# Dividing the attention output in 32x32 blocks on VectorE instead of turning it on TensorE

### What does this kernel compute?

```python
attn = jnp.einsum('blhd,bmhd->bhlm', q, k) / scale
p = jax.nn.softmax(attn, axis=-1)
o = jnp.einsum('bhlm,bmhd->blhd', p, v).reshape(B, L, D)
return o @ Wo.T
```

### What does the change do?

`pvps` is no longer copied. For each pair of heads VectorE turns the bank in 32x32 blocks straight into `oT` (one instruction of 512 columns): within each block of 32 rows a head's 32 values and 32 tokens change places, so tokens stand on the partitions and the sum is a column. It takes the reciprocal of 16 columns, multiplies into `on` (256 columns) and turns that back in 32x32 blocks into the first of the two columns' halves of `oT`, called `o`. The multiplication writes the two heads j side by side, and `values` assigns the heads to rows in the matching order. This is done in slot 1 for pair 1 and in slot 5 for pair 0, of the sequence that has just been through stage B2. `oh` is copied from `o` in SBUF; `ol` is subtracted from `o`, on GpSimd in layer 0 and on VectorE in layer 1. The uses T1a, T1b and T2 of the work banks go, and the output projection waits for `ol` itself.

```diff
@@ bank_uses
-        if g == 1 and L["C"] is not None:
-            uses += ["T1a", "T1b"]
-        if g == 2 and L["C"] is not None:
-            uses.append("T2")
@@ tiles
-        on = sb("on", [P, TC, H, DH], F32)
+        on = sb("on", [P, FC, T], F32)
+        o = oT[:, :, :].rearrange("p (a b) t -> p a b t", a=2)[:, :, 0, :]
-        rsum = sb("rsum", [P, TC, H], F32)
+        rsum = sb("rsum", [P, 2, H], F32)
@@ TensorE, values
-                for j in (2 * pair, 2 * pair + 1):
+                for j in range(2):
...
-                            h = 4 * j + i
-                            last = mm(pvps[32 * i:32 * (i + 1), T * (j % 2):T * (j % 2 + 1)],
+                            h = 8 * pair + 2 * i + j
+                            last = mm(pvps[32 * i:32 * (i + 1), T * j:T * (j + 1)],
@@ TensorE, output_projection
-                b, k = st.bank("T2")
-                after(pe, work_free[b], k + 1)
+                after(pe, o_low, st.n(-1) + 1)
@@ TensorE, step (divide_in and divide_out themselves go too)
-                    if L["C"] is not None:
-                        if g == 1:
-                            divide_in(st, 0)
-                        if g == 2:
-                            divide_out(st)
...
-                    if g == 1 and L["C"] is not None:
-                        divide_in(st, 1)
@@ VectorE
-            def divide(st):
...
+            def divide(st, pair):
+                n = st.n(-1) if pair else st.n(0)
+                k = 2 * n + pair + 1
+                turned = oT[:, 2 * pair:2 * pair + 2, :]
+                heads = turned.rearrange("p j (u w) -> p j u w", w=VW)
+                after(dve, pv_done, k)
+                after(dve, o_high, n)
+                after(dve, o_low, n)
+                v.transpose(flat(turned), pvps[:, :]).then_inc(oT_ready, 1)
+                after(dve, oT_ready, k)
+                v.reciprocal(rsum[:, pair, :].rearrange("p (j u) -> p j u", j=2), heads[:, :, :, DH]).then_inc(sums_inv, 1)
+                after(dve, sums_inv, k)
+                v.tensor_tensor(on[:, pair, :].rearrange("p (u j d) -> p j u d", j=2, d=DH), heads[:, :, :, 0:DH],
+                                rsum[:, pair, :].rearrange("p (j u) -> p j u", j=2)[:, :, :, None]
+                                .to_broadcast([P, 2, T // VW, DH]), ALU.mult).then_inc(o_scaled, 1)
+                after(dve, o_scaled, k)
+                v.transpose(o[:, pair, :], on[:, pair, :]).then_inc(o_turned, 1)
 
             def o_split(st):
-                bank, free = opened(st, "T2")
-                after(dve, o_high, st.n(-1) + 1)
-                v.tensor_tensor(flat(ol[:, :, :]), bank[:, :], flat(oh[:, :, :]).bitcast(F32), ALU.subtract)\
-                 .then_inc(free, 1)
+                n = st.n(-1)
+                after(dve, o_high, n + 1)
+                v.tensor_tensor(ol[:, :, :], o[:, :, :], oh[:, :, :].bitcast(F32), ALU.subtract).then_inc(o_low, 1)
@@ VectorE, step
                     if g == 1 and L["C"] is not None:
-                        divide(st)
+                        divide(st, 1)
...
-                        if L["C"] is not None:
+                        if L["C"] == 1:
                             o_split(st)
...
                         maxima(st, g)
                         if g in (3, 7):
                             clamp_maxima(st, g // 4)
+                    if g == 5 and L["B2"] is not None:
+                        divide(st, 0)
@@ ScalarE, step (store_oT goes, and its three calls)
                     if g == 2 and L["C"] is not None:
-                        bank, _ = opened(st, "T2")
-                        a.copy(flat(oh[:, :, :]), bank[:, :]).then_inc(o_high, 1)
+                        after(act, o_turned, 2 * st.n(-1) + 2)
+                        a.copy(oh[:, :, :], o[:, :, :]).then_inc(o_high, 1)
@@ GpSimd, step
+                    if g == 2 and L["C"] == 0:
+                        n = st.n(-1)
+                        after(pool, o_high, n + 1)
+                        p.tensor_tensor(ol[:, :, :], o[:, :, :], oh[:, :, :].bitcast(F32), ALU.subtract).then_inc(o_low, 1)
```

More of the change, by code:

```diff
@@ L376, in build @@
         pv_done, oT_ready = sem("pv_done"), sem("oT_ready")
-        sums_inv = sem("sums_inv")
-        o_high = sem("o_high")
+        sums_inv, o_scaled, o_turned = sem("sums_inv"), sem("o_scaled"), sem("o_turned")
+        o_high, o_low = sem("o_high"), sem("o_low")
         tanh_ready, silu_ready = sem("tanh_ready"), sem("silu_ready")
@@ L1162, in exps @@
                                  scale=SCORE_SCALE).then_inc(exp_done, 2 if short else 1)
[L1164 to L1172, removed]
             def tanh(st, i):
@@ L1264, in step @@
                     if g == 5 and st.s0 < SPARE:
-                        if L["B2"] is not None:
-                            store_oT(st, 0)
                         if L["B1"] is not None:
```

### What did one profiled run look like?

The page is one execution under the profiler, slowest core; times in us unless marked ns, Lnnn a source line. Parts: engine busy times, 40 slices in busy tenths (PEclk is TensorE's granted clock), DMA queues, the critical chain, the costliest instruction groups (busy, mean ns, idle before and its releaser), DMA issues.

```text
span 977.7 us, 24519 instructions
## 1 busy us (share of the span) xinstructions
PE 925.6 (95%) x8228; PEld 784.7 (80%) x8228; DVE 576.3 (59%) x1141; ACT 527.9 (54%) x1110; POOL 428.4 (44%) x641
## 2 busy tenths in 40 slices
PE   8788999999999999999999999999998999999984
PEld 6355698898988889889888898898897777777752
DVE  3755556556565565655655666555546666667641
ACT  2346546545465465555654654554555666565652
POOL 2765344433444343434443343443443545454522
PEclk9788899999999999999999999999999999999997
DMA  4754423322233223322332134124234666666611
GB/s 132 181 136 109 93 67 69 84 67 45 65 75 76 65 59 71 86 45 65 75 76 65 45 79 108 34 67 107 53 83 124 156 164 163 169 160 168 167 47 36
DMA packets 89423, 91.31 MB, mean 93 GB/s; under 512 B 7984, under 2 KB 70224, under 8 KB 89360
## 3 DMA queue, kind: packets, MB, share of 16 engines
q1 hardware_dynamic: 89360, 90.50, 38.0%
HBM read 60.30 MB, written 29.36 MB: 92 GB/s over the span
## 4 chain that ended last, share of the span: by engine, by line
PE 84%; DVE 4%; POOL 4%; ACT 3%; issue 3%; DMA 1%; SPq 0%; POOLq 0%; DVEq 0%; ACTq 0%
PE work L567 14%; PE work L568 12%; PE work L569 12%; PE pvps L675 9%; PE s2ps L659 7%; PE s1ps L636 6%; PE work L762 4%; PE work L708 3%; PE acc L567 3%; PE acc L568 3%; PE acc L569 3%; PE s1ps L621 2%; PE work L770 2%; PE work L722 1%; DVE nmax L969 1%
## 5 line engine op out<-in xcount | busy, mean ns | idle before, releaser
L1161 ACT ACTIVATE E<-s2ps 128x512 f32<-128x512 f32 x384 | 215.1, 599 | 197.0 <-PE s2ps L659 128.9
L969 DVE TENSOR_REDUCE nmax<-s1ps 128x2 f32<-128x512 f32 x256 | 163.9, 682 | 26.4 <-PE s1ps L636 26.0
L1049 DVE SCALAR_TENSOR_TENSOR th<-th,work 128x256 f32<-128x256 f32 x128 | 54.0, 422 | 173.8 <-ACT th L1179 173.8
L567 PE MATMUL work<-xch,Gh 128*128 128x256 f32 x512 | 155.3, 303 | 0.0
L1473 POOL TENSOR_TENSOR hl<-hf,hh 128x256 fp32r<-128x256 f32 x128 | 94.8, 741 | 132.3 <-PE acc L569 78.1
L569 PE MATMUL work<-xch,Gl 128*128 128x256 f32 x512 | 147.1, 287 | 0.0
L568 PE MATMUL work<-xcl,Gh 128*128 128x256 f32 x512 | 147.1, 287 | 0.0
L659 PE MATMUL s2ps<-stack 100*128 100x256 bf16 x768 | 128.8, 276 | 2.6 <-ACT E L1161 1.4
L567 PEld LDWEIGHTS work<-xch,Gh 128*128 128x128 f32 x512 | 99.6, 195 | 8.2 <-issue 6.6
L962 DVE TENSOR_REDUCE nmax<-s1ps 128x4 f32<-128x512 f32 x128 | 85.4, 684 | 29.5 <-PE s1ps L621 29.4
L675 PE MATMUL pvps<-E,vaug 128*32 128x256 f32 x1536 | 99.0, 392 | 3.0 <-ACT E L1161 3.0
(11 more groups left out here) (135 smaller groups left out, 2212.4 us busy)
## 6 DMA issues: line engine op xcount, KB each, us to landing
scr<-qp SPq DMA_DIRECT2D x64, 192.0 KB, 2.3
scr<-kp SPq DMA_DIRECT2D x64, 192.0 KB, 2.3
stack<-scr SPq DMA_DIRECT2D x64, 192.0 KB, 3.1
stack<-scr SPq DMA_DIRECT2D x96, 128.0 KB, 3.3
stack<-scr SPq DMA_DIRECT2D x32, 384.0 KB, 4.6
stack<-scr SPq DMA_DIRECT2D x32, 256.0 KB, 5.2
X<-xT SPq DMA_DIRECT2D x16, 256.0 KB, 4.6
stack<-scr SPq DMA_DIRECT2D x64, 64.0 KB, 3.2
```

Of the source, the lines that this page charges most:

```text
L567: mm(out, lh, rh, start=first, stop=False, skip_group_check=True)
L969: v.tensor_reduce(nmax[:, g // 4, qh, 2 * (g % 4):2 * (g % 4) + 2], s1ps[u % 2][:, :].rearrange("p (h t) -> p h t", h=2), AX_X, ALU.max, n ...
L1049: v.scalar_tensor_tensor(th[:, i % 2, :], th[:, i % 2, :], 1.0, bank[:, 0:T], ALU.add, ALU.mult).then_inc(silu_ready, 1)
L1161: a.activation(E[:, exp_slot(st.L["B2"], st.full, g, kh), :], s2ps[g % 2 if short else u % 2][:, :], ACT.Exp, scale=SCORE_SCALE).then_inc( ...
```

### What were the times without the change?

| what | value |
|---|---|
| median of 3 runs | 972.63 us (972.04 to 974.24) |
| span of the profiled execution (the page gives no other time for it) | 977.7 us |
| TensorE busy | 925.6 us, 95% |
| VectorE busy | 576.3 us, 59% |
| ScalarE busy | 527.9 us, 54% |
| GpSimd busy | 428.4 us, 44% |

### What happened to the run time?

Change in run time: -4.5%.

The changed kernel takes 928.79 us, median of 4 runs (927.21 to 931.98), against 972.63: ratio 0.9546 (95% interval 0.9526 to 0.9566), 43.8 us less. The profiled execution's span fell from 977.7 to 930.2, 47.5 less.

The account below looks back on a forecast made before the run. TensorE's own work was taken to bound layer 0, a chain through other engines layer 1. Gains of 28.5 (steps 2 to 17), 1.3 (step 1), 11.8 (steps 18 to 31) and 2.2 (drain) gave 972.6 - 43.8 = 928.8 us; range 920 to 947.

Parts of the forecast that it names:

- D: Time one pair of heads holds VectorE: two block transpositions, reciprocal and product; taken as 1.80 us, bounds 1.3 and 3.9.
- Rivals 3 and 4: Slower block transposition: 3, twice as long per fp32 element, D 2.74, 958.6, chance 0.07; 4, D 3.9, 995, chance 0.06.
- What TensorE loses, 1.96 a step: Layer 0: three groups of four transposes leave TensorE, 1.53 for the first two and 0.43 for the third.
- 1.53 go: Layer 0, first transposes to query product: of 2.54 us, 1.01 stays and 1.53 goes.
- TensorE's wait for the diagonals, 0.18: Layer 0, slot 5: pair 0's work delays the diagonals, TensorE waits D - 1.62, so a step gains 1.78.
- ol on GpSimd at nothing: Layer 0, slot 1: GpSimd's new subtraction (1.30) is covered by its 2.03 us idle; costed at nothing, otherwise 1.3 a step.
- Layer 1, 0.84 a step: Layer 1: the split of k and the rest of the loop move 0.84 earlier, a gain of 2.64 - D, 14 steps.
- In slot 5 pair 0 lies in VectorE's waiting time: Layer 1, slot 5: pair 0's added work falls in what was VectorE's waiting time.
- Drain, 2.2: Drain: from the last copy of pvps to the subtraction for ol, 4.90 becomes 2.7, a gain of 2.2.
- Rival 2: Clock: half-clock stretches in each of 16 steps (947.5, chance 0.08) or none (8.5 less, 920.3; 0.04 shared with low D).
- Rival 1: VectorE and GpSimd collide: two collisions of 0.56 eat layer 1's 0.84 in each of 14 steps, 940.6; chance 0.13.

Follow-up runs that it names:

- slot 4: Changed kernel with pair 0's divide issued in slot 4 instead of slot 5 where the attention output belongs to layer 0: 927.08 us, ratio 0.9512.
- both_filled: Kernel with both edits, plus overwritten products keeping TensorE busy in the drain ahead of the output product and mean squares: 924.20 us, ratio 0.9500.
- all_three: Kernel with both edits and filled drain, but layer 1's ol on GpSimd only in steps with no feed-forward left: 924.15 us, ratio 0.9477.
- both edits: Changed kernel with pair 0's divide in slot 4 in layer 0 and ol on GpSimd in layer 1 too: 926.91 us, ratio 0.9503.

### Why the prediction came out, step by step

The forecast of 928.8 met the median to the digit shown. The mechanism held, the exact agreement is luck: the same sum gave 933.9 for the profiled span, which came to 930.2, and its terms missed to both sides.

- **D.** Forecast 1.80, measured 1.85; the transpositions took 0.706 and 0.445. The estimate from the Trainium skill ("VectorE: DVE Perf Modes", section "The three transpose paths"), 0.71 and 0.44, was the nearer one. Rivals 3 and 4, which lived on this unknown, fall.
- **What TensorE loses, 1.96 a step.** Measured 1.82. The step that failed is "1.53 go": I took what stays as units of the usual length, but the unit ahead of the shift transposes now takes 0.54 instead of 0.45. From that unit to the query product pass 1.12, not 1.01, so 1.42 went.
- **TensorE's wait for the diagonals, 0.18.** The mechanism is right (slot 4 removes it); it cost 0.27, the wait of 0.20 and 0.07 in which the broadcast behind it runs longer. So a step gained 1.55, not 1.78. Steps 0 and 1 gained 0.8 each (the sum had 1.3 for step 1 and nothing for step 0), those towards the end of the feed-forward gained more than I had worked out, 1.8 to 3.2. All up to step 18, without the clock, gave 29.3 where the sum had 29.8, which is luck too.
- **ol on GpSimd at nothing.** Right: 1.3 of slack. Undoing it changed no steady step, and made step 13 longer by 0.7.
- **Layer 1, 0.84 a step.** Measured 0.85 in the steady steps; that pair 1 is on the loop was shown by doubling it. "In slot 5 pair 0 lies in VectorE's waiting time" was right for the kernel as it stands, with no more than 0.49 to spare. All of layer 1 gave 10.0 instead of 11.8: the first step (0.2) and the last two (0.7 together; a half-clock stretch of 6.8 at 884.0 lies there, and one of 3.4 at 942.1 in the kernel before) gave less.
- **Drain, 2.2.** From the end of the last values to ol pass 2.69 instead of 4.96, a gain of 2.27. It was given back behind ol, from whose start to the end the kernel before takes 14.69 and the changed one 16.44 (columns of the earlier trace rows):

```profile
962.99:977.68 14.69, 3.91 (x22) 2.96 (x22) 2.55 (x5) 2.77 (x5) 4.23 (x4) 0.72 0.12 41
...
913.76:930.20 16.44, 5.76 (x22) 4.72 (x22) 2.56 (x5) 2.77 (x5) 4.23 (x4) 0.53 0.11 36
```

Half clock in the drain is not new: the kernel before ran at 1.2 GHz from 959.2 to 962.6 and from 969.4 to its end, but at full clock in between, where its output product and mean squares stood. The changed kernel waits 2.81 ahead of that product (1.47 before) and runs at 1.2 GHz from 914.8 to the end, and 0.5 was left. The runs both_filled and all_three, with that wait filled, have the product at full clock again, where the kernel with both edits and no filling ran it at half. I had put no price on the clock behind a TensorE that waits.
- **Rivals.** Rival 2's milder side (no half-clock stretches, 8.5 less) is what the profiled execution shows, and it made up for the terms above: the terms give 39.8, the stretches 7.6, together the 47.4 of the spans. How the 43.8 of the medians divides is open: of the other executions only the mean granted clock is on record (0.961 to 0.977 for the changed kernel), which does not say where stretches lay. The profiled execution of before was a long one. I set its span beside a median time and read 5.1 of difference; where both are on record a time is about 2.2 above its span (974.47 and 972.2), so I estimate that it lay some 7 above the median. Its five stretches, 7.6, would explain that, and the medians would then owe the stretches little; no run shows it. Rival 1's mechanism is real, yet costs the changed kernel nothing in a steady step: in layer 0 product and hl miss each other by 0.18, and in layer 1 pair 0's product takes 0.52 instead of 0.42, within VectorE's waiting time. That it is a matter of place, not of how much is added, I had not seen.

### What carries over to other kernels?

Moving small transposes from a TensorE that sets the time to a VectorE with idle time pays in full only if the new chain stands ahead of nothing that TensorE waits for (pair 0's stood ahead of the diagonals, and 0.27 of the 1.82 was lost); look for the idle time right behind the data (slot 4 here). Before adding or moving an operation of VectorE with two tensors in SBUF, lay GpSimd's timeline beside it: a shift of a few tenths of a microsecond decides whether it costs its length or twice that. And read the granted clock of both traces before dividing a gain among its causes.

### What had not been expected of the hardware

VectorE's chain grew by 0.75 and TensorE's step by 1.45; it grew by 1.5 and the step by 1.55. Half-clock stretches that cost 1.5 us each were there in kernels with some step lengths and not with another, in places where TensorE was busy throughout. In the kernels with pair 0's transposition twice or three times, three such stretches each fell in layer 0 and lengthened a step by 0.5 at most, since TensorE waited for VectorE there anyway. With the transposition twice these three steps were even 0.2 shorter than the others: product and diagonals took 0.42 and 0.68 in them and were not stretched.
